# x read by whole rows, scan planes in step order, and the skip term permuted back by products

**Profile.** One profiled execution on the slowest core, in us unless ns is written; L12 is line 12 of the kernel. 1 busy time (PEld: TensorE's weight loads), 2 busy tenths in 40 slices (PEclk: granted clock), 3 DMA queues, 4 the chain that ended last, 5 costly groups with the idle time before them and its releaser, 6 DMA issues.

```text
span 78.1 us, 1208 instructions; the slowest of 8 cores (76.6 to 78.1 us)
## 1 busy us (share of the span) xinstructions
PE 68.4 (88%) x394; PEld 48.7 (62%) x394; DVE 57.9 (74%) x227; ACT 42.5 (54%) x74; POOL 11.4 (15%) x24
## 2 busy tenths in 40 slices
PE   3996899998994899899999999999999999999200
PEld 1322484663521624498877879888898988999100
DVE  2428478999989699390999999809467398998960
ACT  6104689917499103579699990491927649000330
POOL 3036900000000075300560000000000000000340
PEclk9999999999999758999999999999999999999998
DMA  0869989970000000000000000000000000000013
GB/s 5 155 125 274 338 254 329 260 296 17 8 0 0 0 0 0 0 0 4 0 0 0 0 8 0 0 0 4 0 0 0 0 0 0 8 0 0 0 38 96
DMA packets 2262, 4.34 MB, mean 56 GB/s; under 512 B 200, under 2 KB 1488, under 8 KB 2128
## 3 DMA queue, kind: packets, MB, share of 16 engines
q1 hardware_dynamic: 2256, 4.26, 19.5%
HBM read 4.00 MB, written 0.26 MB: 55 GB/s over the span
## 4 chain that ended last, share of the span: by engine, by line
PE 62%; DVE 19%; DMA 5%; ACT 4%; issue 3%; POOL 2%; POOLq 1%; SPq 1%; DVEq 0%
PE bank L979 19%; PE bank L955 10%; PE bank L960 10%; PE bank L956 10%; DMA X<-in_x 5%; PE bank L847 4%; PE bank L904 3%; POOL rs L330 2%; ACT L403 2%; PE bank L1024 1%; DVE q L607 1%; PE bank L914 1%; PE bank L867 1%; DVE q L609 1%; POOLq L55 1%
## 5 line engine op out<-in xcount | busy, mean ns | idle before, releaser
L457 ACT ACTIVATE glu<-bank,b1g 128x512 f32<-128x512 f32 x16 | 10.9, 689 | 9.5 <-PE bank L960 9.4
L847 PE MATMUL bank<-idle 128*128 128x512 bf16 x48 | 14.3, 451 | 1.6 <-DVE idle L522 1.2
L979 PEld LDWEIGHTS bank<-w_s,hid 128*128 128x128 f32 x128 | 15.0, 192 | 0.5
L979 PE MATMUL bank<-w_s,hid 128*128 128x128 f32 x128 | 15.2, 276 | 0.0
L330 POOL TENSOR_TENSOR rs<-var,half 128x2 f32<-128x2 f32 x8 | 5.9, 737 | 56.9 <-DVE var L503 56.8
L955 PE MATMUL bank<-tT_hi,w_hi 128*128 128x512 f32 (+1 forms) x34 | 13.5, 398 | 0.4 <-ACT tT_hi L440 0.4
L956 PE MATMUL bank<-tT_hi,w_lo 128*128 128x512 f32 (+1 forms) x34 | 12.9, 381 | 0.0
L960 PE MATMUL bank<-tT_lo,w_hi 128*128 128x512 f32 (+1 forms) x34 | 12.6, 381 | 0.0
L847 PEld LDWEIGHTS bank<-idle 128*128 128x128 bf16 x48 | 4.9, 113 | 10.5 <-issue 4.0
L451 ACT ACTIVATE lin<-bank,b1l 128x512 f32<-128x512 f32 x16 | 10.9, 689 | 0.1
L754 DVE SCALAR_TENSOR_TENSOR hid<-glu,lin 128x1024 f32<-128x1024 f32 (+1 forms) x9 | 9.8, 1104 | 0.4
(11 more groups left out here) (134 smaller groups left out, 85.1 us busy)
## 6 DMA issues: line engine op xcount, KB each, us to landing
w_s<-in_w SPq DMA_DIRECT2D x4, 512.0 KB, 8.6
w_s<-in_w SPq DMA_DIRECT2D x1, 1024.0 KB, 13.0
third_s<-in_third SPq DMA_DIRECT2D x1, 348.0 KB, 5.8
X<-in_x SPq DMA_DIRECT2D x2, 128.0 KB, 3.3
out<-fin SPq DMA_DIRECT2D x2, 128.0 KB, 1.9
second_s<-in_second SPq DMA_DIRECT2D x1, 128.0 KB, 4.8
first_s<-in_first SPq DMA_DIRECT2D x1, 99.0 KB, 3.9
b_s<-in_b SPq DMA_DIRECT2D x1, 4.0 KB
```

What stands on the lines that cost most here:

```text
L457: act.activation(glu[:, e, h, :], bank[:, g_slot(e) + h, :], ACT.Silu, bias=b1g[:, e, h:h + 1], scale=ALPHA).then_inc(g_done, 1)
L847: pe.matmul(bank[:, to, :], idle[:, 0:P], idle[:], start=True, stop=True)
L979: return pe.matmul(to, hid[:, e, h, j * P:(j + 1) * P], w2_s[:, e, h * D:(h + 1) * D], start=(h == 0), stop=(h == HB - 1))
```

**Timings so far.**

| | before |
|---|---|
| median of 3 runs | 79.41 us (79.32 to 79.89) |
| profiled execution | 79.94 us |
| its span, slowest core | 78.1 us (cores 76.6 to 78.1) |
| PE busy | 68.4 us, 88% |
| DVE busy | 57.9 us, 74% |
| ACT busy | 42.5 us, 54% |
| moved by DMA | 4.34 MB |

**Reference program.**

```python
# per core: x is (512, 128); n = 32 states, E = 8 experts
def layernorm(x): m, v = mean(x), var(x); return (x - m) / sqrt(v + 1e-5)

z = layernorm(x)                              # outer norm
xn = layernorm(z) * ln_w + ln_b               # inner norm
a = sigmoid(log_gamma) * tanh(xn @ Wa.T + Wa_b)
u = xn @ WB.T + WB_b
ahat, uhat = fft(a), fft(u)                   # over the 32 states
ahat = ahat * sigmoid(2 * (1 - max(|ahat|, 1e-8)))
h[t] = ahat[t] * h[t-1] + uhat[t]             # scan over the 512 tokens
y = real(ifft(h)) @ WC.T + WC_b + D_skip * z  # D_skip * z is the skip term
x = x + layernorm(y)                          # residual uses the raw x
t = rmsnorm(layernorm(x)) * norm_scale        # then top-2 of 8 experts,
x = x + layernorm(layernorm(x) + moe(t))      # each D -> 512 -> 256 -> D
```

**Patch.** x is read once as `XL`, in which partition p holds tokens 4p to 4p+3 (2 KB in a row), by one transfer in place of two; statistics, Z and skip use it. xnT then comes in step order (l, token group), and so do the projections, `ahat`, `gate` and `uhat`: the reads that build S have no stride. The skip term is now in the order of XL; it is brought back to token order by 16 products with `unfold`, a spread identity of 32 rows per quad, after four products for the bias. A second copy of x in tile order is loaded behind the weights, for the residual. `hid` shares the buffer of `lin`. `near` and `H` are still written in token order.

```diff
+THIRD = {"fold": NS, "idft": 2 * P, ...
+    "fold": np.tile(np.eye(NS), (TT, 1))
 ...
-        ones = sb("ones", [1, P])
+        ones = sb("ones", [P, P])
+        XL = sb("XL", [P, L, D])
         X = sb("X", [P, TT, D])
+        unfold = sb("unfold", [P, L, P + 1])
-        hid = sb("hid", [P, NE, HB, T])
+        hid = lin
 ...
         def _(sp):
-            for i in range(PAIRS):
-                sp.dma_start(X[:, tiles(i), :], x[pair_cols(i), :].rearrange(by_tile, p=P)).then_inc(x_in[i], 16)
+            sp.dma_start(XL[:], x.rearrange("(p l) d -> p l d", l=L)).then_inc(xl_in, 16)
             sp.dma_start(first_s[:], first).then_inc(first_in, 16)
 ...
             sp.dma_start(w2_s[:], w2).then_inc(w2_in, 16)
+            sp.dma_start(X[:], x.rearrange(by_tile, p=P)).then_inc(x_in, 16)
 ...
-            act.activation(S[:, 0:2, :, :], bank[:, UHAT, 0:2 * P].rearrange("p (r c l) -> p r l c", r=2, l=L),
+            act.activation(S[:, 0:2, :, :], bank[:, UHAT, 0:2 * P].rearrange("p (r l c) -> p r l c", r=2, l=L),
 ...
+            act.wait_ge(unfold_set, 1)
+            act.activation(unfold[:, :, 0:P - L + 1:L], fold.rearrange("p (o c) -> p o c", o=1).to_broadcast([P, L, C]),
+                           ACT.Identity).then_inc(unfold_done, 1)
             act.activation(minus[:], ident, ACT.Identity, scale=-1.0).then_inc(minus_set, 1)
 ...
-            for i in range(PAIRS):
-                dve.wait_ge(x_in[i], 16)
-                stats(0, i, lambda j: X[:, j, :])
+            dve.memset(unfold[:], 0.0).then_inc(unfold_set, 1)
+            dve.wait_ge(xl_in, 16)
+            for i in range(PAIRS):
+                stats(0, i, lambda j: XL[:, j, :])
 ...
-                    norm(Z[:, j, :], X[:, j, :], 0, 1, j).then_inc(z_done, 1)
+                    norm(Z[:, j, :], XL[:, j, :], 0, 1, j).then_inc(z_done, 1)
 ...
-                loose(norm(skip[:, j, :], X[:, j, :], 0, 0, j))
+                loose(norm(skip[:, j, :], XL[:, j, :], 0, 0, j))
 ...
-            ahat_l = ahat[:].rearrange("p r (c l) -> p r l c", l=L)
-            gate_l = gate[:].rearrange("p (o c l) -> p o l c", o=1, l=L)
+            ahat_l = ahat[:].rearrange("p r (l c) -> p r l c", l=L)
+            gate_l = gate[:].rearrange("p (o l c) -> p o l c", o=1, l=L)
 ...
                 stats(1, i, y_tile)
+            dve.wait_ge(x_in, 16)
 ...
-            pe.wait_ge(x_in[1], 16)
+            pe.wait_ge(xl_in, 16)
 ...
-            def project(k, to):
+            def project(k, to, steps):
+                width = (steps.stop - steps.start) * C
                 for q in range(TT):
-                    if k == 0 and q != 1:
-                        pe.wait_ge(xn0_done if q == 0 else xn1_done if q == 2 else xn2_done, 1)
-                    last = pe.matmul(bank[q * NS:(q + 1) * NS, to, 0:P], wab[:, k, :], xnT[:, q * P:(q + 1) * P],
-                                     start=True, stop=True)
-                last.then_inc(proj_done, 1)
-            project(0, PA)
-            project(1, PU)
+                    tokens = xnT[:].rearrange("d (l p) -> d l p", l=L)[:, steps, q * NS:(q + 1) * NS]
+                    last = pe.matmul(bank[q * NS:(q + 1) * NS, to, steps.start * C:steps.start * C + width], wab[:, k, :],
+                                     tokens, start=True, stop=True)
+                if steps.stop == L:
+                    last.then_inc(proj_done, 1)
+            pe.wait_ge(xn0_done, 1)
+            project(0, PA, slice(0, PT))
+            pe.wait_ge(xn1_done, 1)
+            pe.wait_ge(xn2_done, 1)
+            project(0, PA, slice(PT, L))
+            project(1, PU, slice(0, L))
 ...
             pe.wait_ge(ones_set, 1)
+            for j in range(TT):
+                row = slice(j * NS, j * NS + 1)
+                pe.matmul(tile_of(Y, j), ones[row, :], rows[row, 1, :], start=True, stop=False)
             pe.wait_ge(skip_done, 1)
-            for j in range(TT):
-                pe.matmul(tile_of(Y, j), ident, skip[:, j, :], start=True, stop=False)
-                pe.matmul(tile_of(Y, j), ones[:], rows[0:1, 1, :], start=False, stop=False)
+            pe.wait_ge(unfold_done, 1)
+            flat = unfold[:].rearrange("p l m -> p (l m)")
+            for l in range(L):
+                for q in range(TT):
+                    part_ = slice(q * NS, (q + 1) * NS)
+                    pe.matmul(tile_of(Y, q), flat[part_, l * P:(l + 1) * P], skip[part_, l, :], start=False, stop=False)
```

More of the change, by code:

```diff
@@ L34 @@
 SECOND = {"dft": 2 * P}
-THIRD = {"idft": 2 * P, "wc": D, "rows": 2 * D, "gate_w": NE, "gate_b": NE, "iota": NE,
+THIRD = {"fold": NS, "idft": 2 * P, "wc": D, "rows": 2 * D, "gate_w": NE, "gate_b": NE, "iota": NE,
          "b1": NE * 2 * HB}
@@ L50, in shape_constants @@
         idft[rows, 0, bins], idft[rows, 1, bins] = twice * cos, -twice * sin
-    return {"ident": np.eye(P), "dft": dft, "idft": idft, "iota": np.tile(np.arange(NE), (P, 1))}
+    return {"fold": np.tile(np.eye(NS), (TT, 1)), "ident": np.eye(P), "dft": dft, "idft": idft, "iota": np.tile(np.arange(NE), (P, 1))}
 def build(nc, x, first, second, third, w1, w2, b2, out):
@@ L81, in build @@
         dft = part(second_s, SECOND, "dft").rearrange("p (r m) -> p r m", r=2)
+        fold = part(third_s, THIRD, "fold")
         idft = part(third_s, THIRD, "idft").rearrange("p (r m) -> p r m", r=2)
@@ L107, in build @@
         idle = sb("idle", [P, 512], BF16)
+        XL = sb("XL", [P, L, D])
         X = sb("X", [P, TT, D])
-        Z = sb("Z", [P, TT, D])
-        skip = sb("skip", [P, TT, D])
+        unfold = sb("unfold", [P, L, P + 1])
+        Z = sb("Z", [P, L, D])
+        skip = sb("skip", [P, L, D])
         X1u = sb("X1u", [P, TT, D])
@@ L166, in build @@
         lin = sb("lin", [P, NE, HB, T])
-        hid = sb("hid", [P, NE, HB, T])
-        x_in = [sem(f"x_in{i}") for i in range(2)]
+        hid = lin
+        xl_in = sem("xl_in")
+        x_in = sem("x_in")
+        unfold_set = sem("unfold_set")
+        unfold_done = sem("unfold_done")
         first_in = sem("first_in")
@@ L381, in _ @@
             act.activation(warm[:], two[:], ACT.Sigmoid)
-            centre_last(0, Z, X, 1)
+            centre_last(0, Z, XL, 1)
             act.wait_ge(first_in, 16)
```

**Estimate beforehand.** A serial chain through VectorE, TensorE, ScalarE and GpSimd up to the router, then TensorE busy from 36 to 70 us, bounds the kernel: 79.4 - 0.6 (x) - 0.2 (scan planes) = 78.6 us, range 77.7 to 80.0.

**Effect.** The kernel now needs 0.52% less time.

| | before | changed |
|---|---|---|
| median of 20 runs each | 79.39 us (79.11 to 84.92) | 78.95 us (78.66 to 79.28) |
| ratio, 95% interval | | 0.9948 (0.9931 to 0.9965) |
| profiled execution, its span | 79.94, 78.1 us | 78.92, 77.1 us |
| spans of its cores | 76.6 to 78.1 us | 76.4 to 77.1 us |
| PE busy | 68.4 us | 65.4 us |

What follows compares the result with a forecast made beforehand.

Steps and rivals of the forecast that it cites:

- x by one transfer: Kernel start: all of x lands at about 4.0 us, against a break-even of 4.58; gain 0.6 us.
- the scan planes: Product of ahat and gate: 0.42 us without stride in place of 0.62; with the shorter negated product, gain 0.2 us.
- a gain of over 1%: Whole kernel: faster by over 1%, given chance 0.47, against 0.35 for within 1% and 0.18 for slower by over 1%.
- The slower case that the prediction names: Kernel start: the transfer lands only at 5.48 us, 0.9 us is lost and 0.2 gained, giving 80.1 us.
- The large term: Kernel start: reading x by a single transfer, forecast to gain 0.6 us.
- the small one: Building S: reads of the scan planes without stride, forecast to gain 0.2 us.
- the rule that the single transfer gains: Kernel start: break-even landing of all x is 5.48 us less 0.90 for the first statistics, 4.58 us.
- Skip products, 0 us: Before H: TensorE finishes the skip term some 1 us earlier, but VectorE's scan releases H, so gain 0 us.
- The late second copy of x, called free: Residual's copy of x, needed at 28 us: said to cost nothing.
- the end moving by as much as the chain: Serial chain before 33 us: whatever moves it moves the kernel's end by the same amount.
- The clock, named as a risk: TensorE's granted clock, falling between 27 and 31 us: more idle time ahead may lengthen or shift the fall; smaller risk, unsized.
- a fixed stretch: Experts' products: TensorE taken as busy throughout from 36 to 70 us.

**Why the prediction missed part of its sum.**

The change is worth 0.44 us (79.39 to 78.95, ratio 0.9948), and when it was timed again on another chip 0.28 us (ratio 0.9957). The forecast was 78.6 us, a gain of 0.8: 0.6 for x by one transfer, 0.2 for the scan planes, nothing for the rest. The measured time lies inside the stated range of 77.7 to 80.0 us, but a gain of over 1% was called the likeliest outcome, and 0.5% came. (The slower case that the prediction names, 80.1 us, lies just outside that range; it did not occur, as x landed by 4.2 us and not at 5.48.) The large term was wrong, and the small one is the main cause. A loss of about 0.2 us was not foreseen. The number is nearer than the account behind it, since the planes gave more than forecast while x gave next to nothing; that is luck.

**The main cause of the gain: building S without stride.** S holds the planes of the scan. The prediction gave their new order 0.2 us from one row, a product of the same size that took 0.42 us beside 0.62. It is worth 0.30 us: the way from the gate to the first scan product is 0.98 us in place of 1.28 on every core, since the negated product beside it also shrinks (0.28 for 0.37 us) and the two follow each other. With only this part added to the kernel before, the span averaged over cores fell by 0.31 us, while the whole change brings it down by only 0.17. With only this part undone in the changed kernel, the time rose by 0.45 us, of which 0.29 are these reads and 0.11 a strided write which the undoing itself adds. The Trainium skill ("SBUF — State Buffer", Door 1: The DMA port swizzle) says that each SBUF access which crosses to a new 16-byte line pays a penalty; a step of four float32 is 16 bytes, and the trace agrees, 0.62 against 0.42 us. The sentence after it counts a step of 4 fp32 as free, which the rows here do not bear out.

**The failed step: x by one transfer, 0.6 us.** The landing of all of x was well estimated (4.0 us; 3.72 to 4.18 measured). So was the rule that the single transfer gains if it lands before the old start of the second statistics less the time of the first pair; that time is 0.82 us, not the 0.90 assumed. But the rule was fed with one core, the slowest of one execution, whose second half was there at 5.48 us. Over the eight cores of that same execution the second statistics started at 3.79 to 5.48, mean 4.73 us; after the change at 4.54 to 5.00, mean 4.78. The mean core gained nothing. Late cores can gain, and this fits the little more that the slowest core shows: it stood 0.5 to 0.6 us above the mean before and 0.4 after. That this narrower spread comes from x was not shown by itself. Moreover, some cores could not use earlier statistics, four of eight in the first profile of the changed kernel and two in the second. There 14 products on `idle`, fillers that only keep TensorE busy, run until about 7 us at about 0.43 us each and hold the transposes. The slowest core was 0.60 us earlier than the slowest before at the statistics, but only 0.32 at the Tanh that makes aT. Taking the last four of these products away did start the transposes at 6.0 to 6.7 us, but the kernel took 79.40 us. On seven of eight cores the products on aT then ran at a lower pace (1.11 to 1.22 us for four records in place of 0.71), on five of them with the granted clock seen at half.

**What brings x in early is the reading by rows, not the single transfer.** With x read by rows but in two transfers of 1 KB packets, the second half was there at most 0.2 us after VectorE was ready for it on all eight cores. The kernel took 78.79 us, and the span averaged over cores was 0.47 us under the kernel before, against 0.17 for the change itself, timed on another chip. The single transfer gives up the overlap of the first pair's statistics with the second half's landing, which the prediction saw; that a pair of transfers by rows keeps both, it did not ask. Whether the longer packets do it or the order of the addresses was not tried.

**Skip products, 0 us: the runs agree.** They shrink from 3.3 us to 0.50 + 1.17 us, and H comes no earlier: it is written 10.84 us after the first scan product, 10.83 before. With whole identity products in their place the kernel took 78.98 us, and its mean span was 0.21 us under the kernel before where the change has 0.17.

**The late second copy of x, called free, and the end moving by as much as the chain: not quite.** The copy lands 12.3 us after its issue at 7.35, at about 19.7 us, and its first reader starts at 27.70. But the wait for it stands on VectorE's chain and takes 0.07 us there on every core. The experts' products, which the prediction took as a fixed stretch, last 39.57 us in place of 39.45; why is open. These 0.19 us account for why the whole change brings less in the mean span than its planes alone, 0.17 against 0.31 us.

**The clock, named as a risk, did not turn against the change.** On one chip, the kernel before shows a mean granted clock under 0.968 on 82 of 168 cores, and the changed kernel on none of 96 (none of 160 in its first timing). In the profiled executions of these kernels such cores are those whose clock is at half around 16 to 20 us. With whole identity products put back in the changed kernel they return, 49 of 96. This costs nothing there: H comes 10.8 us after the first scan product on these cores as on the others. The fall that costs lies between about 25 and 30 us, ahead of the first expert product: a core that has it takes 8.02 us from H to that product in place of 7.45. Three of eight cores had it in the profile before, none in the first profile after, and three when the changed kernel was profiled again. Such cores had a mean clock of 0.971 to 0.976 where nothing else fell. Counting cores at 0.970 to 0.977 or below 0.955 as having it, an estimate from these profiles, gives 78 of 424 before and 67 of 256 after. So it is not rarer in the changed kernel, and cannot be what made it faster. What sets which cores have it was not tried.

**What to carry to other kernels.**

Read a wait for a transfer on every core before pricing it: the slowest core of one execution is the one where it happened to be late, and the mean core may have no wait at all. Before counting on earlier data, see what else stands ahead of its consumer in that engine's order, filler products included, and what clock they keep up. When a chain of small VectorE products reads SBUF with a stride of 16 bytes, move the stride to an eviction from PSUM: in this kernel the eviction took no longer and the chain 0.3 us less. And time a change's parts singly: the planes alone brought the mean span down by 0.31 us, the whole change by 0.17.

**What the runs showed of the hardware.**

- A VectorE product of 128x256 float32 took 0.62 us with a stride of four elements and 0.42 without. ScalarE reading PSUM with the same stride took the same 0.37 us as without it, but 0.48 us when it wrote SBUF with it.
- Two transfers of 128 KB in 512-byte packets: the second half was there anywhere from before 3.8 to 5.48 us on eight cores, though 221 KB had been moved in the slowest core's third microsecond. Read by rows in 1 KB packets it was there by 4.21 us on all of them. The Trainium skill ("DMA: Bandwidth & Descriptors", Why a DMA increments its semaphore by 16 and not by 1) says that up to 16 engines finish independently and the semaphore counts them, so that the last one sets the landing; no run here shows which engine was late.
- Sixteen products of 32 rows on four row groups (32 records) took 1.17 us; one record of a product with all 128 rows takes 0.23.
- A wait of VectorE for a transfer that had landed 8 us earlier took 0.07 us (0.27 in place of 0.20 us between two instructions, on every core).
- With four filler products less before 7 us, core 1's granted clock was at half from 8 to 11 us, and the way from Tanh to gate 4.35 instead of 3.85 us. Two other cores lost the same 0.5 us while their clock row read full: the duration of the records shows TensorE's pace there, the row does not.
